# Split output weights kept in device memory and loaded per expert, with the last two attention steps written out by hand

## The chip, the cores and the metric

The kernel runs on one core of one Trainium2 chip. The metric is the device time of one execution in microseconds (us), taken as the median of several executions of the same program.

## The reference, cut to what matters

```python
h = layernorm(emb + (graph @ emb) @ dense_w + dense_b) * gamma + beta   # 32 sequences of 128 tokens, D = 192
# attention of one sequence: 12 heads of 64; scores on 65 diagonals only (offsets -32..32),
# padded with zeros to 128 columns, softmax over all 128
band = Q . roll(K, -offset)                      # zero where the key lies outside the sequence
out  = softmax(pad(band)) @ V
h = h + out @ Wo + bo                            # Q, K, V from layernorm(h)
# two of eight experts for every token
logits = x @ Wr.T ; top2 ; weights = softmax(top2)        # x = layernorm(h)
y_e = gelu(x @ Wi[e].T + bi[e]) @ Wout[e].T + bo[e]       # 192 -> 768 -> 192
h = h + sum over the two chosen experts of weight * y_e   # 4096 tokens x 2
```

Products that must be exact in float32 are made of "high" and "low" parts: a value is rounded to the short format (`f32r`), the rounded part is subtracted from it, and the parts are multiplied one by one. Weights are split in this way on the chip.

## The kernel before, in words

The program has two parts that follow each other on all five engines. The order on every engine is the order of the code; engines wait for each other by semaphores. The attention part (`attention_part`) runs a loop over steps s = 0 to 31, one sequence in each, as a pipeline. In step s TensorE (`pe`) forms the scores of sequence s and the values of s and s - 1, turns the softmax of sequence s - 2 (`turn_prob`), weighs the values with it (`weigh`) and multiplies by Wo (`output`); every second step has the router (`turn_x2`, `router`) of a finished pair. Products go through a ring of three PSUM banks (`ring_order`), which ScalarE (`act`) and VectorE (`dve`) empty.

The diagonals of a sequence's scores are taken by a way through device memory: SyncE (`sp`) writes the scores to `shear` (`write_scores`, L273) and reads them back with a row step longer by one (`read_band`, L282) into `prob`. Then VectorE takes the maximum (`maximum`, L848), GpSimd (`pool`) subtracts it (L451), ScalarE takes the exponential (L613) and VectorE normalises (`normalise`, L857 to L867). All plain DMAs are issued by SyncE and stand in its queue in that order; GpSimd issues the indirect ones.

In every step the loop also prepares the experts' first weights: `load_raw`, `high_raw` (ScalarE), `low_raw` (GpSimd), `store_split` (L315) put the parts of Wi into the device tensor `w_up`. The output weights (`wout`) are only loaded behind the loop: eight `load_out` (L359) of 576 KB fill half of the tile `w_out`, ScalarE's `out_high` writes the high part beside it, VectorE's `out_low` (L961, L1533) makes the low part in place, and `out_split` counts it.

The routing is planned in six batches of token tiles: `choose` picks the experts, `rank` and `place` compute a slot for every token, and GpSimd's `scatter` (L471) writes weight and token number to `slots`, two indirect DMAs for each of the 32 sequences (`SCATTER_AT` says at which step). The last batches come behind the loop: after the last sequence's `residual2` (L877 to L883) stand `place`, the last router, a last `choose` and `place`, twenty small planning instructions, and the last scatters.

The expert part (`expert_part`) begins when all 64 scatters have landed (`fetched`). It goes through 71 tiles of 128 slots: SyncE loads the slots of a tile (`load_pair`, L1392), GpSimd gathers its token rows (`gather`, L1433), TensorE turns them (L1561), multiplies by Wi of the tile's expert (`up`, L1576), turns the activation (L1588) and multiplies by Wout (`down`, L1599); GpSimd adds the rows to the output with an accumulating indirect DMA (`add`, L1445). An add waits for the one two tiles before to land, and at a change of expert for the one just before. Gathers are issued six tiles ahead, in the same GpSimd order as the adds. The first weights of expert e (`load_up`) and the flag `ready(e)` are placed between the loads of slots in SyncE's order.

## Time and profile before

| | |
|---|---|
| median of 3 runs | 903.48 us (895.93 to 904.71) |
| the profiled execution | 902.5 us |
| its span, first to last instruction | 900.7 us |
| TensorE busy | 798.5 us, 89% of the span |
| VectorE, ScalarE, GpSimd busy | 62%, 48%, 53% |
| granted TensorE clock, mean | 0.962 of full speed |
| chain that ended last: TensorE, VectorE, DMA | 75%, 10%, 7% |

The profiled execution's time is 1.8 us more than its span. TensorE is busy nearly throughout the attention loop and nearly throughout the expert part; between 490 and 574 us, where the last sequences end and the routing is finished, it is not. "Granted clock" is the share of the full 2.4 GHz that TensorE was given; 0.50 is 1.2 GHz.

### The profile page before, as it was taken

The numbers are of one execution on the slowest core, as the hardware profiler recorded it, in microseconds if no ns is written. First come the engines' busy times: TensorE is split into PE (matmuls) and PEld (weight loads), VectorE is DVE, ScalarE is ACT, GpSimd is POOL, SyncE is SP. The second block draws the span as 40 slices with busy tenths as digits, with TensorE's granted clock in tenths as the row PEclk, the third lists the DMA queues.
The fourth block names the chain that finished last, engine by engine and source line by source line (L and its number), as shares of the span: only waits on it lengthen the run. The fifth ranks groups of instructions, "written<-read, shape, count | busy, mean of one in ns | idle before, by whom it ended". The sixth has DMA issues, their size and how long they took to land.

```text
span 900.7 us, 19641 instructions
## 1 busy us (share of the span) xinstructions
PE 798.5 (89%) x6264; PEld 740.2 (82%) x6264; DVE 560.3 (62%) x1435; ACT 436.3 (48%) x873; POOL 478.2 (53%) x466
## 2 busy tenths in 40 slices
PE   1387999999999999999989771599999999999995
PEld 1376999999899999989988671498999999999994
DVE  3644777776886778777764555755555555555553
ACT  3224555555565555555555433344444444444441
POOL 4455443554357555755353555446655565665543
PEclk9988999999999999999999885699999999999998
DMA  8114545554565657564565769468433333333210
GB/s 196 49 49 139 144 130 160 155 139 125 140 171 129 165 124 156 144 136 123 137 158 100 160 175 205 139 160 244 58 58 52 53 52 53 53 56 53 37 16 1
DMA packets 167099, 103.42 MB, mean 115 GB/s; under 512 B 76651, under 2 KB 154669, under 8 KB 167003
## 3 DMA queue, kind: packets, MB, share of 16 engines
q1 hardware_dynamic: 148874, 81.89, 36.5%
q0 software_dynamic: 17216, 17.92, 11.3%
q10 hardware_dynamic: 912, 2.36, 1.0%
q8 instruction: 57, 0.93, 0.5%
q14 instruction: 40, 0.32, 0.1%
HBM read 52.45 MB, written 51.28 MB: 115 GB/s over the span
## 4 chain that ended last, share of the span: by engine, by line
PE 75%; DVE 10%; DMA 7%; issue 3%; POOL 2%; ACT 1%; SPq 1%; DVEq 0%; POOLq 0%; ACTq 0%
PE ps_h L1576 14%; PE ps_y L1599 13%; PE ps_r L1131 10%; PE ps_o L1188 7%; PE ps_r L1139 5%; PE ps_hT L1588 5%; PE ps_s L1155 5%; PE ps_o L1180 4%; PE ps_r L1165 4%; PE ps_m L1110 2%; PE ps_m L1102 2%; DMA prob<-shear 2%; DMA shear<-score 2%; DMA w_dense<-in_dense_b 1%; PE ps_m L1207 1%
## 5 line engine op out<-in xcount | busy, mean ns | idle before, releaser
L1445 POOL DMA_INDIRECT out_rows<-ffn_yw,ffn_pair x71 | 112.0, 1577 | 117.3 <-DMA out_rows<-ffn_yw,ffn_pair 73.5
L1576 PE MATMUL ps_h<-w_in_all,ffn_xT 128*128 (+1 forms) x710 | 144.3, 349 | 0.6 <-issue 0.5
L1576 PEld LDWEIGHTS ps_h<-w_in_all,ffn_xT 128*128 128x128 f32 (+1 forms) x710 | 114.5, 191 | 18.2 <-issue 1.2
L1519 DVE TENSOR_TENSOR ffn_y_part<-ps_y,ffn_out_b 128x192 f32<-128x192 f32 x71 | 25.4, 358 | 131.9 <-PE ps_y L1599 131.9
L1483 ACT ACTIVATE ffn_hT_hi<-ps_hT 128x512 fp32r<-128x512 f32 (+1 forms) x142 | 62.0, 489 | 83.8 <-PE ps_hT L1588 82.6
L1475 ACT ACTIVATE ffn_h<-ps_h 128x768 f32<-128x768 f32 x71 | 57.8, 814 | 80.4 <-PE ps_h L1576 80.4
L451 POOL TENSOR_TENSOR prob<-prob,band_max 128x780 f32<-128x780 f32 x32 | 49.0, 1530 | 86.0 <-DVE band_max L852 85.9
L1433 POOL DMA_INDIRECT ffn_x<-x_rows,ffn_pair x71 | 77.2, 1087 | 30.7 <-issue 20.1
L1599 PE MATMUL ps_y<-w_out,ffn_hT_hi 128*128 x426 | 91.9, 351 | 0.7 <-ACT ffn_hT_hi L1483 0.7
L566 ACT ACTIVATE score<-ps_s 128x1024 f32<-128x1024 f32 x64 | 52.0, 812 | 82.1 <-PE ps_s L1155 82.1
L1139 PE MATMUL ps_r<-w_v,xT 128*128 128x384 f32 (+1 forms) x320 | 74.5, 363 | 0.9 <-DVE probT L770 0.9
L471 POOL DMA_INDIRECT slots<-entry,pos x64 | 65.0, 1015 | 18.6 <-issue 17.7
L1512 DVE TENSOR_TENSOR ffn_hT_lo<-ps_hT,ffn_hT_hi 128x512 fp32r<-128x512 f32 (+1 forms) x142 | 72.6, 554 | 2.8 <-ACT ffn_hT_hi L1483 0.7
L1131 PE MATMUL ps_r<-xT,w_q 128*128 128x256 f32 (+1 forms) x480 | 72.3, 299 | 2.0 <-DVE xT L831 2.0
L1188 PE MATMUL ps_o<-w_o,oT 128*128 128x192 f32 x384 | 72.1, 340 | 0.5 <-ACT oT L566 0.5
L1599 PEld LDWEIGHTS ps_y<-w_out,ffn_hT_hi 128*128 128x128 f32 x426 | 70.9, 188 | 1.0 <-issue 0.9
L1131 PE MATMUL ps_r<-xT,w_k 128*128 128x256 f32 (+1 forms) x480 | 67.5, 288 | 1.2 <-ACT v L566 1.2
L1131 PEld LDWEIGHTS ps_r<-xT,w_q 128*128 128x128 f32 (+1 forms) x480 | 63.3, 198 | 4.7 <-issue 4.7
L1188 PEld LDWEIGHTS ps_o<-w_o,oT 128*128 128x128 f32 x384 | 65.0, 198 | 0.8 <-ACT oT L566 0.8
L1131 PEld LDWEIGHTS ps_r<-xT,w_k 128*128 128x128 f32 (+1 forms) x480 | 61.4, 191 | 1.7 <-ACT v L566 1.5
L1599 PE MATMUL ps_y<-w_out,ffn_hT_lo 128*128 x426 | 61.4, 280 | 0.0
L1165 PE MATMUL ps_r<-ident,prob 128*128 128x128 f32 x384 | 58.1, 276 | 2.3 <-DVE qk_odd L770 2.3
(179 smaller groups left out, 1667.5 us busy)
## 6 DMA issues: line engine op xcount, KB each, us to landing
shear<-score SPq DMA_DIRECT2D x32, 768.0 KB, 4.8
prob<-shear SPq DMA_DIRECT2D x32, 390.0 KB, 4.3
w_in_all<-w_up SPq DMA_DIRECT2D x8, 1152.0 KB
w_out<-in_wout SPq DMA_DIRECT2D x8, 576.0 KB, 11.3
up_raw<-in_wi SPq DMA_DIRECT2D x8, 384.0 KB
w_up<-up_hi SPq DMA_DIRECT2D x8, 384.0 KB
w_up<-up_raw SPq DMA_DIRECT2D x8, 384.0 KB
w_up<-up_hi SPq DMA_DIRECT2D x16, 192.0 KB
```

Of the source, the lines that this page charges most:

```text
L471: pool.indirect_dma_start(slots, bass.IndirectOffsetOnAxis(ap=pos[:, c, n:n + 1], axis=0), entry[:, c, n, :], None).then_inc(scattered, 16)
L1131: mm = pe.matmul(bank[:, h * 2 * S:(h + 1) * 2 * S], w_split[m][0:n, cw, c0:c0 + P], xT[p % 3][0:n, cx, :], start=i == 0, stop=i == len(TE ...
L1139: mm = pe.matmul(bank[:, 0:A // 2], xT[p % 3][0:k, cx, j * S:(j + 1) * S], w_v[0:k, cw, half * (A // 2):(half + 1) * (A // 2)], start=i == ...
L1165: mm = pe.transpose(bank[:, (h % 4) * S:(h % 4 + 1) * S], prob[:, t % 3, h], ident[:])
L1188: mm = pe.matmul(ps_attn, oT[:, c, :], w_o[:, c, :], start=c == 0, stop=c == AC - 1)
L1433: pool.indirect_dma_start(x[k][:], None, x2_rows, bass.IndirectOffsetOnAxis(ap=token(t), axis=0), bounds_check=T - 1, oob_is_err=False).th ...
L1445: pool.indirect_dma_start(out, bass.IndirectOffsetOnAxis(ap=token(t), axis=0), yw[t % 3][:], None, bounds_check=T - 1, oob_is_err=False, c ...
L1475: act.activation(h[t % 2][:], ps_h[t % 2][:, 0:F], ACT.Gelu).then_inc(gelu_done, 1)
L1483: act.activation(hT_hi[:, c0:c1, :], ps_hT[:, c0 * P:c1 * P].rearrange("p (c s) -> p c s", s=P), ACT.Copy).then_inc(hT_high, 1)
L1512: dve.tensor_tensor(hT_lo[:, c0:c1, :], ps_hT[:, c0 * P:c1 * P].rearrange("p (c s) -> p c s", s=P), hT_hi[:, c0:c1, :].bitcast(f32), ALU.s ...
L1576: mm = pe.matmul(ps_h[t % 2][:, c0:c1], xT[k][0:n, cx, :], w_in[0:n, bass.ds(e, 1), cw, c0:c1].rearrange("p o f -> p (o f)"), start=i == 0 ...
L1599: mm = pe.matmul(ps_y[:, 0:n], hT[:, c, :], w_out[:, bass.ds(e, 1), c, 0:n].rearrange("p o n -> p (o n)"), start=c == 0 and hT is hT_hi, s ...
```

## The change

The output weights take the way of the first weights. At steps s = 4e (`OUT_AT`) SyncE loads `wout` of expert e into a raw tile (`load_down`, 576 KB); at step 4e + 1 ScalarE makes the high part (`high_down`), at 4e + 2 GpSimd subtracts it (`low_down`), and at 4e + 3 SyncE stores both parts to a new device tensor `w_down` (`store_down`, twice 576 KB). Behind the loop only expert 0 is loaded, `w_out` whole from `w_down` (1152 KB) and `w_in`. In the expert part `load_weights(e)` brings both weights of expert e (three DMAs, 1152 + 198 + 1152 KB) and SyncE's `ready(e - 1)` and nine `load_pair` follow each. `out_high`, `out_low`, `out_split` are gone.

The loops of all engines end at step 29 (`LOOP = B - 2`), and steps 30 and 31 are written out together with what followed them: the scores of both sequences come first, and the operations on ScalarE, VectorE, GpSimd and SyncE are put in another order. Eight scatters of steps 22 to 27 are issued two sequences at a time in steps 22 to 25, and the scatters of sequences 20 to 31 lie behind the loop.

```diff
-LAST_STEP = B + 3
+LOOP = B - 2
+OUT_AT = {4 * e: e for e in range(NE)}
-SCATTER_AT = {**{n + 14: (n,) for n in range(14)}, 28: (14, 15), 29: (16, 17), 30: (18, 19), 31: (20, 21)}
+SCATTER_AT = {**{n + 14: (n,) for n in range(8)}, 22: (8, 9), 23: (10, 11), 24: (12, 13), 25: (14, 15),
+              28: (16, 17), 29: (18, 19)}
 # SyncE
+            def load_down(e):
+                if e:
+                    sp.wait_ge(down_out, 32 * e)
+                sp.dma_start(down_raw[:], dram["wout"][e].rearrange("(c p) n -> p c n", p=P)).then_inc(down_in, 16)
+            def store_down(e):
+                sp.wait_ge(down_lo_done, e + 1)
+                sp.dma_start(w_down[e, :, :, 0:D], down_hi[:].bitcast(f32)).then_inc(down_out, 16)
+                sp.dma_start(w_down[e, :, :, D:2 * D], down_raw[:]).then_inc(down_out, 16)
+            write_scores(B - 2)
+            store_h2(NP - 3)
+            load_raw(RAW_AT[B - 2])
+            store_x2(NP - 3)
+            write_scores(B - 1)
+            read_band(B - 2)
+            read_band(B - 1)
...
 # GpSimd
+            def low_down(e):
+                pool.wait_ge(down_hi_done, e + 1)
+                pool.tensor_tensor(down_raw[:], down_raw[:], down_hi[:].bitcast(f32), ALU.subtract).then_inc(down_lo_done, 1)
...
-            for n in range(22, 26):
+            for n in range(22, 25):
                 scatter(n)
             rstd2_(NP - 1)
-            for n in range(26, B):
+            for n in range(25, B):
                 scatter(n)
 # VectorE behind the loop, the first operations
+            maximum(B - 3)
+            turned(B - 4, 1)
+            norm2(NP - 3)
+            normalise(B - 3)
+            values(B - 2, 0)
+            place(IN_STEPS - 1, True, False)
+            residual2(B - 4)
+            values(B - 1, 0)
+            turned(B - 3, 1)
+            maximum(B - 2)
+            place(IN_STEPS - 1, False, True)
+            take_logits(NP - 3)
+            residual2(B - 3)
+            normalise(B - 2)
             maximum(B - 1)
...
 # expert part, SyncE
+            for e in range(2, NE):
+                load_weights(e)
+                ready(e - 1)
+                for t in range(9 * e - 2, 9 * e + 7):
+                    load_pair(t)
 # expert part, VectorE
-            for e in range(1, 5):
-                out_low(e)
             for t in range(AHEAD):
                 low(t)
-            for e in range(5, NE):
-                out_low(e)
```

SyncE's queue from the scores of step 31 to the expert part, before; `shear` is the way of the diagonals, `out_rows` and `x_rows` are the finished rows of a pair:

```order
L273 DMA shear<-score 1536x1x128
L282 DMA prob<-shear 128x12x65
L315 DMA w_up<-up_hi 64x768 x2
L315 DMA w_up<-up_raw 64x768
...
L294 DMA x_rows<-x 128x2x192
L295 DMA x_rows<-x 128x2x64
L359 DMA w_out<-in_wout 128x6x192 x2
L365 DMA w_in_all<-w_up 128x3x768
L367 DMA w_in_all<-w_up 66x768
L359 DMA w_out<-in_wout 128x6x192 x6
L288 DMA out_rows<-h 128x2x192
```

The same queue in the changed kernel, from the scores of step 30:

```order
L282 DMA shear<-score 1536x1x128
L297 DMA out_rows<-h 128x2x192
L311 DMA up_raw<-in_wi 64x768
...
L304 DMA x_rows<-x 128x2x64
L282 DMA shear<-score 1536x1x128
L291 DMA prob<-shear 128x12x65 x2
L324 DMA w_up<-up_hi 64x768 x2
...
L363 DMA w_down<-down_hi 768x1x192
L364 DMA w_down<-down_raw 768x1x192
L372 DMA w_out<-w_down 128x2304
L378 DMA w_in_all<-w_up 128x3x768
L380 DMA w_in_all<-w_up 66x768
```

Both writes of scores now stand ahead of both reads of bands, and one weight load of expert 0 stands where eight loads of `wout` were.

GpSimd from the subtraction of sequence 29's maximum to the last scatter, before; `prob<-prob,band_max` is that subtraction, `up_raw` the split of the first weights, `rstd` the last step of a layernorm, `slots` the scatter:

```order
L451 TENSOR_TENSOR prob<-prob,band_max_1 128x12x65
L471 DMA slots<-entry,pos 33920x2 x4
L451 TENSOR_TENSOR prob<-prob,band_max_0 128x12x65
L456 TENSOR_TENSOR up_raw<-up_raw,up_hi 65x768
L471 DMA slots<-entry,pos 33920x2 x4
L461 TENSOR_SCALAR ve<-mv 128x2
L463 TENSOR_TENSOR rstd<-ve,minus_half 128x2
L451 TENSOR_TENSOR prob<-prob,band_max_1 128x12x65
L471 DMA slots<-entry,pos 33920x2 x8
L461 TENSOR_SCALAR ve<-mv 128x2
L463 TENSOR_TENSOR rstd<-ve,minus_half 128x2
L471 DMA slots<-entry,pos 33920x2 x12
```

The same stretch in the changed kernel:

```order
L474 TENSOR_TENSOR prob<-prob,band_max_1 128x12x65
L484 TENSOR_TENSOR down_raw<-down_raw,down_hi 128x1152
L498 DMA slots<-entry,pos 33920x2 x4
L474 TENSOR_TENSOR prob<-prob,band_max_0 128x12x65
L479 TENSOR_TENSOR up_raw<-up_raw,up_hi 65x768
L488 TENSOR_SCALAR ve<-mv 128x2
L490 TENSOR_TENSOR rstd<-ve,minus_half 128x2
L474 TENSOR_TENSOR prob<-prob,band_max_1 128x12x65
L498 DMA slots<-entry,pos 33920x2 x6
L488 TENSOR_SCALAR ve<-mv 128x2
L490 TENSOR_TENSOR rstd<-ve,minus_half 128x2
L498 DMA slots<-entry,pos 33920x2 x14
```

The scatters between the last two subtractions are gone, and 14 scatters instead of 12 stand behind the last `rstd`.

## Rows read from the trace of the kernel before

**Rows 1.** Busy time by stretch: from:to, us, each engine (count), PEclk, DMA share, GB/s.
```profile
100.00:480.00 380.00, 375.14 (x3353) 346.51 (x3351) 276.46 (x667) 215.41 (x403) 200.09 (x204) 1.00 0.57 141
...
592.00:594.00 2.00, 2.00 (x16) 1.76 (x13) 1.90 (x7) 0.87 (x2) 0.13 (x1) 1.00 1.09 349
640.00:880.00 240.00, 240.00 (x1639) 227.18 (x1638) 133.89 (x381) 114.98 (x275) 141.86 (x107) 1.00 0.31 48
```

**Rows 2.** TensorE in order of time: start, us, line, tiles, idle before and releaser.
```profile
469.18 0.66 PE L1165 MATMUL ps_r<-ident,prob 128*128 128x128 f32 x4 [2.31 <-DVE qk_odd L770]
...
569.54 0.45 PE L1561 MATMUL ps_xT<-ident,ffn_x 128*128 128x128 f32 x1 [21.42 <-DMA ffn_x<-x_rows,ffn_pair]
...
583.21 2.01 PE L1576 MATMUL ps_h<-w_in_all,ffn_xT 128*128 x10
...
587.60 2.01 PE L1576 MATMUL ps_h<-w_in_all,ffn_xT 128*128 x10
...
617.11 0.33 PE L1561 MATMUL ps_xT<-ident,ffn_x 128*128 128x128 f32 x1 [1.15 <-DMA ffn_x<-x_rows,ffn_pair]
```

**Rows 3.** Chain of waits, 450 to 620 us: start, us, what.
```profile
456.95 8.53 DMA prob<-shear
...
493.73 9.19 DMA shear<-score
502.93 6.56 DMA prob<-shear
509.51 0.98 DVE band_max L848
...
521.68 0.98 DVE band_max L848
...
556.15 6.37 DMA slots<-entry,pos
...
567.83 4.30 DMA ffn_x<-x_rows,ffn_pair
...
609.81 7.26 DMA ffn_x<-x_rows,ffn_pair
```

**Rows 4.** Groups of instructions by form, whole run: count, busy us, mean ns, idle before.
```profile
L451 POOL TENSOR_TENSOR prob<-prob,band_max 128x780 f32<-128x780 f32 x32 | 49.0, 1530 | 86.0 <-DVE band_max L852 85.9
...
L456 POOL TENSOR_TENSOR up_raw<-up_raw,up_hi 128x768 fp32r<-128x768 f32 x8 | 14.7, 1831 | 0.0
...
L566 ACT ACTIVATE w_out<-w_out 128x1152 fp32r<-128x1152 f32 x8 | 9.3, 1159 | 4.4 <-DMA w_out<-in_wout 4.4
```

**Rows 5.** SyncE's DMA issues in order of time, step 28.
```profile
465.75 0.56 SPq L273 DMA_DIRECT2D shear<-score  x1
...
470.87 0.36 SPq L282 DMA_DIRECT2D prob<-shear  x1
```

**Rows 6.** VectorE in order of time, 508 to 576 us.
```profile
514.85 0.96 DVE L867 TENSOR_TENSOR prob<-prob,r_denom 128x780 f32<-128x780 f32 x1
...
539.54 0.18 DVE L883 BATCH_NORM_AGGREGATE mv<-stats 128x2 f32<-128x6 f32 x1
...
565.17 5.21 DVE L1533 TENSOR_TENSOR w_out<-w_out 128x1152 fp32r<-128x1152 f32 x4
```

**Rows 7.** GpSimd in order of time, 536 to 604 us.
```profile
541.43 1.06 POOL L471 DMA_INDIRECT slots<-entry,pos  x1 [0.59 <-DVE entry L956]
...
556.15 0.97 POOL L471 DMA_INDIRECT slots<-entry,pos  x1 [0.30 <-issue]
...
567.83 2.17 POOL L1433 DMA_INDIRECT ffn_x<-x_rows,ffn_pair  x1 [0.31 <-DMA ffn_pair<-slots]
570.31 1.00 POOL L1433 DMA_INDIRECT ffn_x<-x_rows,ffn_pair  x1 [0.30 <-issue]
...
593.87 1.59 POOL L1445 DMA_INDIRECT out_rows<-ffn_yw,ffn_pair  x1 [4.51 <-DMA out_rows<-ffn_yw,ffn_pair]
```

**Rows 8.** Issue to landing of the scatters to slots, 200 to 440 us.
```profile
DMA to landing us min/median/max: 2.6/5.6/8.3
```

More of the change, by code:

```diff
@@ L59, in ring_order @@
         order += [x for x in row if x]
+    order += [("turn", B - 4, i) for i in range(3)] + [("v", B - 2, 0), ("v", B - 2, 1), ("v", B - 1, 0)]
+    order += [("turn", B - 3, i) for i in range(3)] + [("v", B - 1, 1)]
+    order += [("turn", t, i) for t in (B - 2, B - 1) for i in range(3)]
     return {x: i for i, x in enumerate(order)}
@@ L219, in attention_part @@
         scattered = sem("scattered")
-        out_raw, out_hi = [sem(f"out_raw{e}") for e in range(NE)], sem("out_hi")
+        down_in, down_hi_done, down_lo_done, down_out = (
+            sem("down_in"), sem("down_hi_done"), sem("down_lo_done"), sem("down_out"))
         plan = sem("plan")
@@ L367, in load_up @@
                 sp.dma_start(w_in_all[0:66, e, 3].bitcast(f32), w_up[e, 3, 0:66]).then_inc(weights_in[e], 16)
-            for s in range(B):
+            for s in range(LOOP):
                 p, odd = s // 2, s % 2
@@ L525, in gpsimd_part @@
             assert made[0] == ALL_MADE, made[0]
-            for s in range(B):
+            for s in range(LOOP):
                 p, odd = s // 2, s % 2
@@ L554, in gpsimd_part @@
                         scatter(n)
+            rstd2_(NP - 3)
+            subtract_max(B - 3)
+            low_down(NE - 1)
+            for n in range(20, 22):
+                scatter(n)
+            subtract_max(B - 2)
+            low_raw(RAW_AT[B - 2])
             rstd2_(NP - 2)
             subtract_max(B - 1)
-            for n in range(22, 26):
+            for n in range(22, 25):
                 scatter(n)
             rstd2_(NP - 1)
-            for n in range(26, B):
+            for n in range(25, B):
                 scatter(n)
@@ L682, in scalar_part @@
                 qk(0, j)
-            for s in range(B):
+            for s in range(LOOP):
                 p, t, odd = s // 2, s - 2, s % 2
@@ L747, in scalar_part @@
                     high_raw(RAW_AT[s])
+                if s - 1 in OUT_AT:
+                    high_down(OUT_AT[s - 1])
+            scores(B - 2, 0)
+            turned(B - 4, 0)
+            scores(B - 2, 1)
+            turned(B - 4, 2)
+            scores(B - 1, 0)
+            scores(B - 1, 1)
+            exps(B - 3)
+            values(B - 2, 1)
+            exp_gap(IN_STEPS - 1)
+            fill(B - 3)
+            o_t(B - 4, 0)
+            o_t(B - 4, 1)
+            high_raw(RAW_AT[B - 2])
+            turned(B - 3, 0)
+            turned(B - 3, 2)
+            values(B - 1, 1)
+            x2_t(NP - 3)
+            o_t(B - 3, 0)
+            o_t(B - 3, 1)
+            exps(B - 2)
+            fill(B - 2)
             turned(B - 2, 0)
@@ L986, in vector_part @@
             x_parts(1)
-            for s in range(B):
+            for s in range(LOOP):
                 p, t, odd = s // 2, s - 2, s % 2
@@ L1237, in tensor_part @@
             pe.wait_ge(late_in, 32)
-            for s in range(B):
+            for s in range(LOOP):
                 p, t, odd = s // 2, s - 2, s % 2
@@ L1310, in tensor_part @@
                         values(s, 1)
+            scores(B - 2, 0)
+            turn_prob(B - 4, 0)
+            scores(B - 2, 1)
+            turn_prob(B - 4, 1)
+            turn_prob(B - 4, 2)
+            scores(B - 1, 0)
+            values(B - 2, 0)
+            scores(B - 1, 1)
+            for u in range(3):
+                weigh(B - 4, u)
+            values(B - 2, 1)
+            rank(IN_STEPS - 1, NP - 4)
+            output(B - 4)
+            values(B - 1, 0)
+            for u in range(3):
+                turn_prob(B - 3, u)
+            values(B - 1, 1)
+            turn_x2(NP - 3, NP, IN_STEPS)
+            for u in range(3):
+                weigh(B - 3, u)
+            router(NP - 3)
+            output(B - 3)
             for u in range(3):
                 turn_prob(B - 2, u)
-            turn_x2(NP - 2, NP, IN_STEPS)
             for u in range(3):
                 weigh(B - 2, u)
+            turn_x2(NP - 2, NP, IN_STEPS)
+            output(B - 2)
             router(NP - 2)
-            output(B - 2)
             for u in range(3):
```

116 lines of the change are left out of this document (47 added, 69 removed).

## The prediction

> **What bounds the kernel now.** I read the busy time by stretch first, then TensorE in order of time, then the chain of waits through the place where TensorE is idle, and last GpSimd and VectorE there. In the loop TensorE is busy for 375.14 of 380 us and in the expert part for 240 of 240 us [rows 1]; what other engines do there costs nothing as long as it doesn't make TensorE wait. A tile of the expert part takes 587.60 - 583.21 = 4.39 us, all of it TensorE [rows 2]. The time that can be won lies between: TensorE waits 21.42 us in one piece for the first gathered rows [rows 2]. The chain through that gap reads backwards: the gather of the second tile (4.30 us), the last scatter to `slots`, 6.37 us from its issue to its landing, before it GpSimd's train of scatters, before that the last sequences, whose diagonals come late: the scores of step 30 take 9.19 us to be written and 6.56 us to be read back [rows 3]. So the reader should see a chain of small steps, not a busy engine.
>
> The trace is of one execution of 902.5 us (span 900.7, 1.8 us around it), 1.0 us under the median of 903.48. The three runs differ by 9 us among themselves, about 1%; less than 1% can't be told from no change.
>
> **Loop, steps 0 to 29.** ScalarE gets eight copies of 1.16 us, the same instruction as today's behind the loop [rows 4]. GpSimd gets eight subtractions of 128x1152: by the one of 128x768 (1.83 us) 1.5 times that, 2.75 us, by the one of 128x780 (1.53 us) 2.26 us [rows 4]; I take 2.75, since the operand types are nearer. GpSimd is busy for 200.09 and ScalarE for 215.41 of 380 us [rows 1], so 22 us more on GpSimd and 9 on ScalarE over the loop find room. They are not free where an engine runs in order: ScalarE's copy waits for a load issued a step earlier, and behind it stand the evictions of the next scores; GpSimd's stands behind four scatters in steps 22 and ahead of the next subtraction of a maximum. One step's delay is taken up because the softmax has a whole step until it is turned.
>
> The DMAs matter more. Each expert adds a load of 0.59 MB and stores of 1.18 MB to SyncE's queue every fourth step. At the 349 GB/s seen with whole weights [rows 1] the stores take 3.4 us, at half that rate 6.8. They stand right in front of the next write of scores, which takes 470.87 - 465.75 = 5.1 us today in a step of that kind [rows 5]. What a late band costs is seen once: the read that took 8.53 us [rows 3] ended in a wait of 2.31 us of TensorE for VectorE [rows 2]. Elsewhere nothing of the kind waits, so a delay of some 3 us is mostly absorbed. With seven such stores in the loop I put the loop at +2 us; bounds are -2.3 (the scatters are gone from steps 26 and 27, and that wait with them) and 7 x 2.31 = +16.
>
> **Steps 30 and 31 and the end of the attention.** The scores of both sequences are now formed at once, but the band of step 30 goes the same way as before, and its read now stands behind the write of step 31's scores, 0.79 MB or 2.3 us at 349 GB/s, of which I count 1.3 since load and store of other tiles left its neighbourhood. It lands at about 510.8 instead of 509.5 [rows 3]. From that maximum to the end of its normalising are 515.81 - 509.51 = 6.3 us [rows 3, 6]. In the new order the next maximum, of step 31, follows there, at 517.1; before it came at 521.68 [rows 3], 4.6 us later, because sequence 29's output and a placing stood in between. From it to the last `residual2` were 539.72 - 521.68 = 18.0 us [rows 3, 6]; I add 1.1 because the turning of sequence 30 is no longer done beforehand. Term: -3.5 us. Bounds: if the write of step 30's scores took 5.1 as in step 28 instead of 9.19 [rows 3, 5], another -4.1, to -7.6; if the read takes 8.53 as in step 27 [rows 3] and the whole 2.3 us of the write are added, -0.5.
>
> **Scatters.** Before, 12 stand behind the last `rstd`, (556.15 - 541.43) / 11 = 1.34 us apart [rows 7]. Now there are 14: +2.7. The first of them no longer waits for the last but one placing, 0.59 us [rows 7]: -0.6. Term +2.1. So of the 3.5 us gained ahead of it, GpSimd gives back more than half; the last placing, which needs the last router, still comes well before its scatters. The last scatter lands 6.37 us after its issue while the loads of `wout` and of expert 1 run; now expert 0's weights have long landed and nothing runs. Other scatters landed in 2.6 to 8.3 us, in the middle 5.6, beside the loop's DMAs [rows 8]; the lowest is the nearest to an idle queue, I take 3.0. Term -3.4 us, bounds -0.8 and -3.8.
>
> The Trainium skill (DMA: Bandwidth & Descriptors, section Anatomy of one DMA — SWDGE (gpsimd) path) gives about 2.0 us of fixed cost for such a DMA. No scatter in the rows is as short; by it the estimate would come to 898.5.
>
> **Start of the expert part.** Four `out_low` of VectorE, 5.21 us [rows 6], ran beside the gathers, and the gather issued in that time took 2.17 us instead of the 1.00 of the next [rows 7]; it is the one in the chain. The subtractions are gone: -1.2 us, at least 0. The other three had the first tile's work for cover.
>
> **Weights during the expert part.** Before, 1.38 MB for each expert came there, now 2.56 MB for experts 1 to 7, 7.3 us each at 349 GB/s. SyncE puts nine slot loads after each, which keeps it from being one burst. None comes too late: nine tiles take 39.5 us. But the gathers share the DMA engines. While weights came, an add waited 4.51 us for the one before it [rows 7], a gather took 7.26 us [rows 3], and TensorE lost 1.15 us [rows 2]. I expect that loss to come twice, +1 us; bounds are -1.15 and the rival below.
>
> **Sum.** +2 - 3.5 + 2.1 - 3.4 - 1.2 + 1 = -3.0 us; 902.5 - 3.0 = **899.5 us**, and by the median half a microsecond more. This is within 1% of no change.
>
> **Rivals.** *The tail pays in full (faster).* If the bands of steps 27 and 30 come as quickly as in undisturbed steps, the loop gives -2.3, the tail -7.6, the landing -3.8 and the expert part -1.15: with +2.1 and -1.2 that is -14, so 888.5. For it speaks that these slow DMAs all lie where scatters and stores meet, and the scatters were moved; against it that the stores of step 29, ahead of step 30's write, are the same. 25%.
>
> *The weights starve the gathers (slower).* Two adds are in flight, so GpSimd's pace is half a landing; above 2 x 4.39 = 8.8 us a landing it is slower than TensorE, and the lead of six tiles drains. 7.26 us [rows 3] is already near. Priced by the row: a gather caught in a load comes 7.26 - 4.39 = 2.9 us late, 7 x 2.9 = 20 us if each load does it, in place of 1: 918; for two in three 912. For it: twice the bytes, in rows of 9 KB of a partition. Against it: three experts' weights came in one piece before and cost 1.15 us. 12%.
>
> The Trainium skill (DMA: Bandwidth & Descriptors, section SWDGE vs HWDGE vs iDMA) says that an SDMA engine goes round between the queues; a gather then waits for a portion of weights at each turn. The 7.26 us agree; it speaks against this change and gives this rival its mechanism.
>
> *The stores hold up the scores (slower).* If each of seven stores makes the next band late as in step 27, +16 for +2: 913.5. TensorE waiting for VectorE in steps 5, 9, ... 29 would show it. 6%.
>
> *The new order doesn't shorten the tail:* the band of step 30 is all that counts and the last `residual2` stays at 539.7; then 903, inside my range, with 10%. That leaves 47% for the forecast itself.
>
> **Range and chances.** 889 to 912 reaches to the faster rival and to the slower ones' lower part. Over 1% faster: the faster rival and a little of the forecast's edge, 0.27; within 1%: 0.55; slower: 0.18.
>
> **What would show it.** In the changed kernel's profile: the last `residual2` some 2 us earlier than 539.7 (loop and tail together); 14 scatters in a row, the last landing about 3 us after its issue; the second gather's issue 1.0 us long; TensorE's first wait for gathered rows still about 20 us; the DMA share between 570 and 650 us higher than now, waits of TensorE for `ffn_x` of 2 us together. I am wrong if TensorE waits repeatedly in the loop in steps after a store, if gathers delay tiles all the way to the last load of weights, or if the band of step 30 comes before 505 us.

## The result, and the profile after

The change makes the kernel slower: 913.42 us in the median of four runs (911.09 to 914.91) beside 900.11 us for the kernel before; the ratio is 1.0127, 95% interval 1.0089 to 1.0165. In a second comparison it was 1.0118 (1.0079 to 1.0157). The prediction, 899.5 us with a range to 912, was wrong, and on the wrong side of no change.

The profiled execution took 912.72 us (span 910.9). The places where time went and came from are read in the order in which the prediction spoke of them. First the loop, in TensorE's score products of the even pairs (the last figures are the start of the first and of the last product; the last belongs to sequence 29), before and after:

```profile
L1155 PE MATMUL ps_s<-qk_even x384: 272/272/374, 51.9 to 480.5; 64*128 64x128 f32 x192
```

```profile
L1217 PE MATMUL ps_s<-qk_even x384: 272/272/374, 49.5 to 482.5; 64*128 64x128 f32 x192
```

From 428.6 us it has become 433.0 us. The stretch of the loop by busy time, the answer to [rows 1]:

```profile
100.00:480.00 380.00, 370.77 (x3308) 341.36 (x3307) 287.11 (x660) 217.68 (x404) 218.25 (x212) 1.00 0.68 172
```

TensorE is busy for 370.77 us where it was for 375.14, at the same full clock; GpSimd has 18 us more work, and the DMA share has gone from 0.57 to 0.68. What TensorE waited for between 100 and 490 us (us in total, times, longest), the two longest of each, before and after; `qk_odd` stands for the work that follows a late band, `x` for the normalised rows that VectorE makes:

```profile
PE ps_r L1165 <- DVE qk_odd L770: 2.3, 1, 2.3
PE ps_m L1120 <- DVE x L770: 1.1, 2, 0.9
```

```profile
PE ps_m L1182 <- DVE x L824: 5.6, 5, 1.5
PE ps_r L1227 <- DVE qk_odd L824: 3.7, 3, 1.8
```

The waits for `x` grew by more, 4.5 us, than those behind late bands, 1.4 us. Behind the loop, from the last scores of sequence 29 to the last `residual2`, and then to the first gathered rows, VectorE, GpSimd and TensorE answer to [rows 6], [rows 7] and [rows 2]; the chain of waits answers to [rows 3] (start, us, what):

```profile
537.34 0.18 DVE L937 BATCH_NORM_AGGREGATE mv<-stats 128x2 f32<-128x6 f32 x1
```

```profile
504.23 10.34 DMA prob<-shear
...
555.90 4.97 DMA slots<-entry,pos
587.35 8.17 DMA ffn_pair<-slots
598.97 8.42 DMA ffn_pair<-slots
610.83 10.28 DMA ffn_pair<-slots
624.54 10.13 DMA ffn_pair<-slots
```

```profile
566.00 1.01 POOL L1512 DMA_INDIRECT ffn_x<-x_rows,ffn_pair  x1 [0.31 <-DMA ffn_pair<-slots]
```

The last `residual2` came 2.2 us earlier than before although the loop ended later: 54.8 us behind the scores of sequence 29 instead of 59.0. The maxima of steps 30 and 31 on VectorE, which stood at 509.51 and 521.68 us [rows 3], did not come earlier:

```profile
514.59 0.97 DVE L902 TENSOR_REDUCE band_max<-prob 128x12 f32<-128x780 f32 x1 [3.55 <-DMA prob<-shear]
...
522.57 0.96 DVE L902 TENSOR_REDUCE band_max<-prob 128x12 f32<-128x780 f32 x1
```

The last scatter landed 4.97 us after its issue (6.37 before), and the second gather's issue took 1.01 us (2.17 before). Its rows reached TensorE no sooner, 4.7 us after the issue began for 4.35 before (572.18 - 567.83 us in the kernel before):

```profile
570.72 0.48 PE L1631 MATMUL ps_xT<-ident,ffn_x 128*128 128x128 f32 x1 [2.28 <-DMA ffn_x<-x_rows,ffn_pair]
```

Then the expert part. Before, the chain ran mostly through TensorE there, with one gather of 7.26 us [rows 3]; now it runs through loads of slots that take 8 to 10 us each. TensorE in order of time, with the idle time ahead of it and what ended it:

```profile
567.78 0.45 PE L1631 MATMUL ps_xT<-ident,ffn_x 128*128 128x128 f32 x1 [21.40 <-DMA ffn_x<-x_rows,ffn_pair]
...
605.75 0.33 PE L1631 MATMUL ps_xT<-ident,ffn_x 128*128 128x128 f32 x1 [3.00 <-DMA ffn_x<-x_rows,ffn_pair]
...
619.69 0.47 PE L1631 MATMUL ps_xT<-ident,ffn_x 128*128 128x128 f32 x1 [4.89 <-DMA ffn_x<-x_rows,ffn_pair]
...
658.56 0.33 PE L1631 MATMUL ps_xT<-ident,ffn_x 128*128 128x128 f32 x1 [1.27 <-DMA ffn_x<-x_rows,ffn_pair]
```

The long wait is as long as in [rows 2]; but the later one of 1.15 us has become three, 9.16 us. Busy time of the first 100 us behind the first `up` (engines, then granted clock, DMA share, GB/s):

```profile
572.00:592.00 20.00, 19.52 (x109) 17.68 (x109) 7.41 (x21) 8.84 (x19) 5.31 (x5) 0.79 0.88 272
592.00:612.00 20.00, 17.00 (x115) 15.86 (x114) 9.75 (x28) 8.54 (x20) 8.33 (x7) 1.00 0.73 199
612.00:632.00 20.00, 15.11 (x88) 14.22 (x87) 7.46 (x21) 6.24 (x15) 10.16 (x8) 0.83 0.90 269
632.00:652.00 20.00, 20.00 (x139) 18.87 (x138) 11.12 (x33) 9.50 (x24) 10.84 (x9) 1.00 0.79 203
652.00:672.00 20.00, 18.73 (x130) 17.52 (x128) 10.82 (x31) 8.54 (x20) 12.92 (x10) 1.00 0.69 174
```

Besides the idle time the third stretch shows a granted clock of 0.83: part of it, around the wait of 4.89 us, ran at 1.2 GHz. By an estimate from these rows the waits are some 8 us of the longer expert part (9.16 - 1.15) and the clock some 3 (0.17 of 20 us). From the first `up` to the last `down` this execution took 327.9 us, before 316.2 (up L1576 from 573.4, down L1599 to 889.6). The account of the two profiled spans is then: start -2.4 (the first score product came at 49.5 to 53.1 us in the profiles of all kernels here), loop +4.4, tail -4.2, from `residual2` to the first `up` +0.7, expert part +11.7 us: 10.2 us together.

### The profile page after: what moved, and what is told of

Same layout as the page of the kernel before. It is cut to its first block, busy times and chain, and to the rows that moved or that the text cites. A ratio compares the mean times of both kernels' runs of the same rounds, so it can differ in the third digit from the quotient of the medians.

```text
span 910.9 us, 19661 instructions
## 1 busy us (share of the span) xinstructions
PE 797.2 (88%) x6264; PEld 737.0 (81%) x6264; DVE 569.1 (62%) x1427; ACT 435.4 (48%) x873; POOL 497.1 (55%) x474
## 4 chain that ended last, share of the span: by engine, by line
PE 59%; DVE 12%; DMA 11%; POOL 6%; issue 6%; SPq 4%; ACT 1%; POOLq 0%; DVEq 0%
PE ps_y L1669 11%; PE ps_h L1646 10%; PE ps_r L1193 8%; PE ps_o L1250 5%; DMA ffn_pair<-slots 4%; PE ps_r L1201 4%; PE ps_hT L1658 4%; PE ps_s L1217 4%; PE ps_o L1242 3%; PE ps_r L1227 3%; POOL slots L498 3%; DMA prob<-shear 2%; PE ps_m L1172 2%; PE ps_m L1164 2%; SPq L1474 1%
## 5 line engine op out<-in xcount | busy, mean ns | idle before, releaser
L1669 PE MATMUL ps_y<-w_out,ffn_hT_hi 128*128 x426 | 93.9, 356 | 0.7 <-ACT ffn_hT_hi L1562 0.7
L1512 POOL DMA_INDIRECT ffn_x<-x_rows,ffn_pair x71 | 75.0, 1056 | 30.8 <-issue 20.4
L498 POOL DMA_INDIRECT slots<-entry,pos x64 | 64.8, 1013 | 18.6 <-issue 18.4
L1669 PEld LDWEIGHTS ps_y<-w_out,ffn_hT_hi 128*128 128x128 f32 x426 | 72.8, 191 | 1.0 <-issue 0.9
L1250 PE MATMUL ps_o<-w_o,oT 128*128 128x192 f32 x384 | 69.1, 330 | 2.7 <-ACT oT L602 2.7
L1250 PEld LDWEIGHTS ps_o<-w_o,oT 128*128 128x128 f32 x384 | 61.7, 190 | 3.3 <-ACT oT L602 3.3
```

The costliest lines, as they stand in the source:

```text
L498: pool.indirect_dma_start(slots, bass.IndirectOffsetOnAxis(ap=pos[:, c, n:n + 1], axis=0), entry[:, c, n, :], None).then_inc(scattered, 16)
L1250: mm = pe.matmul(ps_attn, oT[:, c, :], w_o[:, c, :], start=c == 0, stop=c == AC - 1)
L1512: pool.indirect_dma_start(x[k][:], None, x2_rows, bass.IndirectOffsetOnAxis(ap=token(t), axis=0), bounds_check=T - 1, oob_is_err=False).th ...
L1669: mm = pe.matmul(ps_y[:, 0:n], hT[:, c, :], w_out[:, bass.ds(e, 1), c, 0:n].rearrange("p o n -> p (o n)"), start=c == 0 and hT is hT_hi, s ...
```

## The experiments

Four stretches are used below. **Loop**: first to last score product of the even pairs. **Tail**: from there to the last `residual2`. **Link**: from there to the first `up`. **Expert**: first `up` to last `down`. They come from one profiled execution of each kernel; the ratio, to the kernel before on the same chip, is over all runs and carries the verdict.

| kernel | median us | ratio, 95% | loop | tail | link | expert |
|---|---|---|---|---|---|---|
| before | 900.11 | 1 | 428.6 | 59.0 | 33.9 | 316.2 |
| before_again | 901.56 | one run | 427.1 | 55.8 | 37.0 | 317.2 |
| after | 913.42 | 1.0127 (1.0089-1.0165) | 433.0 | 54.8 | 34.6 | 327.9 |
| after_again | 912.07 | 1.0118 (1.0079-1.0157) | 433.9 | 54.2 | 34.9 | 320.5 |
| tail_only | 904.97 | 1.0040 (1.0004-1.0076) | 432.9 | 55.1 | 37.1 | 315.2 |
| weights_only | 917.26 | 1.0178 (1.0130-1.0225) | 433.4 | 58.8 | 32.5 | 322.5 |
| loop_no_dma | 906.41 | 1.0074 (1.0037-1.0112) | 429.8 | 54.7 | 34.6 | 322.6 |
| loop_no_split | 911.40 | 1.0119 (1.0057-1.0181) | 433.5 | 53.8 | 34.6 | 323.1 |
| own_queue | 913.81 | 1.0100 (1.0061-1.0139) | 435.5 | 57.6 | 34.5 | 320.5 |
| half_bytes | 906.29 | 1.0017 (0.9983-1.0050) | 437.5 | 55.9 | 35.3 | 314.8 |
| pairs_first | 911.09 | 1.0073 (1.0041-1.0105) | 434.2 | 54.6 | 34.8 | 319.7 |
| out_in_tail | 930.72 | 1.0269 (1.0237-1.0302) | 437.6 | 56.9 | 59.8 | 314.5 |
| spread_paced | 910.65 | 1.0105 (1.0068-1.0141) | 433.0 | 58.7 | 34.3 | 321.1 |
| tail_spread | 901.35 | 1.0025 (1.0000-1.0051) | 427.2 | 54.6 | 35.8 | 316.6 |
| short_rows | 903.61 | 1.0025 (0.9991-1.0058) | 434.1 | 54.7 | 34.3 | 317.1 |
| wide_store | 902.35 | 1.0003 (0.9976-1.0030) | 432.3 | 54.6 | 33.9 | 316.2 |
| wide_store_spread | 903.92 | 1.0019 (0.9989-1.0049) | 434.8 | 55.3 | 33.8 | 316.6 |
| quiet | 902.03 | 1.0001 (0.9969-1.0034) | 431.4 | 56.2 | 34.1 | 315.9 |

The median of the kernel before moved between 900.1 and 905.1 us from one group of runs to the next, so medians of different groups are not to be compared; the ratios are. The same kernel's parts vary too: the expert part of the changed kernel was 327.9 us in one execution and 320.5 in another, so the first comparison above shows its worst stretch at its worst. It was expected at 322 to 328 in `after_again`, and missed.

The edits are shown cut to the lines that do it; waits and counts that follow from them are left out.

**The two halves apart.** `tail_only` has the written-out steps, with `wout` loaded and split as before; `weights_only` has the weights by way of device memory, with the old steps 30 and 31.

> The last two steps are written out as in the changed kernel, with its scatters, but the output weights come and are split as before. Theory (the parts add up, and the tail alone is a gain): the loop as before, scores of step 30 at about 492.5 us; the last residual2 about 6 us earlier behind them, so at 533 to 534; 14 scatters for 12 (+2); the last landing as before, 6.4 us, since wout is loaded beside it; the expert part as before, 327 to 328 us from its first up to the end. Together 895 to 897 us, 0.5% under the kernel before. Rival (the scatters that now stand in pairs in steps 22 to 25 cost the loop its 4 us, not the weights): scores of step 30 at 496 to 497 us and a time of 900.

> The output weights go through device memory as in the changed kernel, steps 30 and 31 and the tail stand as before, with before's scatters. Theory (the weights carry both losses): the loop about 4 us later, the expert part about 11 us longer, the last scatter landing some 1 to 2 us sooner; together 912 to 917 us. Rival (the loss in the loop comes from the scatters' new steps): the loop as before and only the expert part longer, 908 to 911 us.

The weights carry the loss: alone they cost 1.8%. The tail alone is no gain either, 0.4% slower, so the theory of `tail_only` fails: its 55.1 us are shorter than the old tail's, but its loop was longer, as its rival has it, and its link 37.1 us with `wout` loading beside the last scatters (33.9 and 37.0 in the two profiles of the kernel before). The two losses add up to more than the 1.2 to 1.3% of the whole change; why is not shown.

**The loop.** `loop_no_dma` leaves out the loads and stores of experts 1 to 7, `loop_no_split` the copies and subtractions.

```diff
 # loop_no_dma
-                if e:
-                    sp.wait_ge(down_out, 32 * e)
-                sp.dma_start(down_raw[:], ...
+                if e == 0:
+                    sp.dma_start(down_raw[:], ...
...
             def store_down(e):
                 if e:
+                    return
...
 # loop_no_split, SyncE
-                sp.dma_start(w_down[e, :, :, 0:D], down_hi[:].bitcast(f32)).then_inc(down_out, 16)
+                sp.dma_start(w_down[e, :, :, 0:D], down_raw[:]).then_inc(down_out, 16)
...
 # loop_no_split, GpSimd
-                    if s - 2 in OUT_AT:
-                        low_down(OUT_AT[s - 2])
...
 # loop_no_split, ScalarE
-                if s - 1 in OUT_AT:
-                    high_down(OUT_AT[s - 1])
```

> The changed kernel without the loads and stores of the output weights of experts 1 to 7 in the loop (all experts take expert 0's rows from device memory, so the output is that of other weights); the copies of ScalarE and the subtractions of GpSimd stay. If the transfers delay the bands: scores of step 30 back to 492 to 493 us, no wait of TensorE over 1 us for qk_odd, some 4 us off the time: 909. If the eight subtractions on GpSimd delay the maxima and the rstd: scores of step 30 stay at 496 to 497 and the time at 913.

> The changed kernel without the eight copies and subtractions in the loop; the raw rows are stored twice, so the transfers stay as they are and the output is that of wrong low halves. If the transfers delay the bands: scores of step 30 stay at 496 to 497 us, time 913. If GpSimd's subtractions do: 492 to 493 us, time 909.

Without the transfers the loop took 429.8 us and half a per cent of the time came back, though the intervals of the two ratios overlap; without ScalarE's and GpSimd's work it stayed at 433.5. So in these single profiles it is taking out the transfers, not the engines' work, that shortens the loop. The waits say that it is not the transfers alone: without them TensorE's waits behind late bands fall from 3.7 to 0.4 us and those for `x` stay at 4.6; without the engines' work those for `x` fall from 5.6 to 1.5 us, but the loop is no shorter (there is a new wait of 2.0 us for ScalarE).

**The expert part: queue, bytes, place.** In the expectations of this group the expert part is counted to the end of the kernel, 11 us more than in the table. `own_queue` issues the weights from ScalarE; `half_bytes` leaves out the output weights of experts 1 to 7; `pairs_first` puts all weights behind the 71 loads of slots; `out_in_tail` loads all output weights behind the attention's last bands.

```diff
 # own_queue, ScalarE: load_weights with act.dma_start
+            weights_at = {0: 1, 2: 2, 5: 3, 8: 4, 11: 5, 14: 6, 17: 7}
+                if t in weights_at:
+                    load_weights(weights_at[t])
 # half_bytes
-                sp.dma_start(w_out[:, e].bitcast(f32), dram["w_down"][e]).then_inc(weights_in[e], 16)
 # out_in_tail, behind load_up(0)
+            for e in range(1, NE):
+                load_out(e)
+            for e in (1, 2):
+                load_up(e)
```

> The changed kernel with the weights of experts 1 to 7 issued by ScalarE instead of SyncE in the expert part, at about the same times, so that no load of slots stands behind weights in one queue. Theory A (the loads of slots queue behind the weights and hold up the gathers): the waits of TensorE for gathered rows after the start fall from 9.2 us to about 1, the expert part from 339 to 328 us, time 902. Theory B (the weights share the DMA engines, and the first adds, which are issued one after the other has landed, take 9 us each instead of 7.5): the same waits, 336 to 341 us, time 912 to 914.

> The changed kernel without the loads of the output weights of experts 1 to 7 in the expert part (all experts use expert 0's, so the output is that of other weights): 1.38 MB for each expert instead of 2.56, as in the kernel before, at the same places in SyncE's queue. Theory A (slots queue behind weights): the queue is shorter too, so about half of the loss returns: 333 us, time 907. Theory B (bytes beside the first adds): most of the loss returns, expert part 328 to 332 us, waits after the start under 3 us, time 903 to 906. If neither the bytes nor the queue is the cause: 339 us and 913.

> The changed kernel with all 71 loads of slots first in SyncE's queue and the weights of experts 1 to 7 behind them, from about 635 us on instead of 575 us: the same bytes, beside later adds. The inputs give tiles only to experts 0, 6 and 7 (31, 32 and 2 tiles), so no tile waits for them. Theory B (the loss lies with the first adds, while TensorE has no lead): the wait of 4.9 us and the adds' first stretch go back, expert part 327 to 331 us, time 901 to 905. Theory A says the same of the slots. Rival C (weights cost a little wherever they run, by bandwidth): the waits only move to 640 to 690 us, 336 us or more, time 911 to 913.

> The changed kernel with the output weights of experts 1 to 7 and all weights of experts 1 and 2 loaded behind those of expert 0, from about 516 us on, while the scatters run and the DMA engines moved 18 GB/s; the expert part loads only the input weights of experts 3 to 7, 1.38 MB each. Theory B: the expert part falls to 326 to 329 us, the scatters' train keeps its pace of 1.3 us, its last landing stays at 5 us since the loads are done by 550 us; time 900 to 903. Rival D (the loads hold up the stores of x2 and the last scatters, as in the kernel before): the last landing 6 us or more and up(0) 2 to 3 us later, time 904 to 906. If the weights were not the cause of the longer expert part: 913.

Theory A falls: with a queue of their own the loads of slots were still slow, and the time stayed 1.0% over the kernel before (TensorE's waits fell to 2.8 us, but they were 3.0 in `after_again` too). The loads of slots from 572 to 662 us, in the kernel before, in `own_queue` and in `short_rows`, which comes below (count, KB each, median us from issue to landing):

```profile
ffn_pair<-slots SPq DMA_DIRECT2D x64, 1.0 KB, 1.8
```

```profile
ffn_pair<-slots SPq DMA_DIRECT2D x62, 1.0 KB, 6.3
```

```profile
ffn_pair<-slots SPq DMA_DIRECT2D x54, 1.0 KB, 2.6
```

So these small loads are held up by the weights even from another queue. The Trainium skill (DMA: Bandwidth & Descriptors, Issuing engines are not separate DMA queues) says that issuing from several engines saves only the time of issue; the run agrees. Without the output weights the whole loss of the expert part is gone (314.8 us). `pairs_first` bears theory B out in part only: the wait of 4.9 us is gone (four waits, 2.4 us together) and its expert part, 330.8 us to the end of the kernel, is just within B's range, but the ratio is 1.0073. It moved the transfers to 655 to 705 us, where TensorE has its lead, and lost time there again, with the DMA engines full:

```profile
655.00:675.00 20.00, 20.00 (x137) 18.75 (x137) 11.05 (x32) 9.43 (x24) 10.56 (x8) 1.00 1.06 357
675.00:705.00 30.00, 27.49 (x181) 25.03 (x180) 14.75 (x42) 12.95 (x31) 15.86 (x12) 1.00 1.03 335
```

`out_in_tail` shortened the expert part as theory B said and lost everything ahead of it, by rival D's mechanism at ten times its price. SyncE's issues there (start, us):

```profile
535.00 4.02 SPq L372 DMA_DIRECT2D w_out<-w_down  x7
539.13 0.38 SPq L378 DMA_DIRECT2D w_in_all<-w_up  x1
539.55 14.14 SPq L380 DMA_DIRECT2D w_in_all<-w_up  x1
553.80 1.42 SPq L378 DMA_DIRECT2D w_in_all<-w_up  x1
555.28 16.63 SPq L380 DMA_DIRECT2D w_in_all<-w_up  x1
```

Behind eight transfers of 1.18 MB an issue of SyncE takes 14 us, and another two later 17; the store of the last pair's rows, on which the gathers depend, comes behind them in SyncE's order. The link grew from 34 to 60 us.

**Pace and scatters.** The scatters of sequences 8 to 11 go back to one sequence a step, with the new weights and paced loads (`spread_paced`) and with the old weights (`tail_spread`); the two kernels once more beside them.

```diff
-SCATTER_AT = {**{n + 14: (n,) for n in range(8)}, 22: (8, 9), 23: (10, 11), 24: (12, 13), 25: (14, 15),
-              28: (16, 17), 29: (18, 19)}
+SCATTER_AT = {**{n + 14: (n,) for n in range(12)}, 26: (12, 13), 27: (14, 15), 28: (16, 17), 29: (18, 19)}
 # spread_paced, expert part
+                sp.wait_ge(h_mm, 4 * e)
                 load_weights(e)
```

> The changed kernel with two edits: the scatters of sequences 8 to 11 one sequence a step again (12 to 15 in pairs in steps 26 and 27), and the weights of expert e loaded only once TensorE has done the up products of 4e tiles, one expert every four tiles, the loads of slots between them. The inputs give no tile to an expert other than 0 before the 32nd. Theory: in the loop the wait of TensorE in step 25 for the late band goes, and from the first scores to the last of sequence 29 it takes 430 to 433 us (433 to 438 in the five profiles of this loop so far); in the expert part, from the first up to the last down, 315 to 318 us (320 to 328 with unpaced weights, 314.8 with half the bytes). Time 902 to 905. Rival (bytes cost the same wherever they run): expert part 320 us or more. Rival (scatters don't matter, the transfers of the weights alone make the bands late): the loop at 434 to 437.

> The kernel with only the tail written out, and the scatters of sequences 8 to 11 one sequence a step again. Theory (four scatters in each of steps 22 to 25 made the band of step 24 late): the loop from the first scores to the last of sequence 29 falls from 432.9 us to 428 to 430, the wait of 3.34 us of TensorE goes; time 898 to 901, a little under the kernel before. Rival (the loop's length only varies from run to run): 432 to 434 us and 904.

> The changed kernel once more beside the others: 911 to 915 us; the loop 433 to 438 us from the first scores to the last of sequence 29, the expert part 322 to 328 us from the first up to the last down.

> The kernel before once more, to see how much its parts vary from one profiled execution to another: the loop 427 to 431 us (428.6 in the first profile), the expert part 315 to 318 us (316.2).

Pacing did not help: 321.1 us with one expert's load at a time, as the first rival has it, so it is not that several loads come together. The scatters stay open: `tail_spread` lost the wait of 3.34 us that `tail_only` had in step 25 and 5.7 us of its loop, but its ratio, 1.0025 (1.0000 to 1.0051), is no gain over the kernel before, and with the new weights the same edit left the loop at 433.0.

**The form of the transfers.** An own queue, another place and another pace had not removed the loss, leaving the loads out had; the length of their pieces was still to be tried. A load of `w_out` moves 9.2 KB in a row for each partition; the page's count of DMA packets by size shows them. Before, after, and in `wide_store`, below:

```profile
DMA packets 167099, 103.42 MB, mean 115 GB/s; under 512 B 76651, under 2 KB 154669, under 8 KB 167003
```

```profile
DMA packets 180793, 122.28 MB, mean 134 GB/s; under 512 B 77034, under 2 KB 167340, under 8 KB 179674
```

```profile
DMA packets 181946, 122.30 MB, mean 136 GB/s; under 512 B 77162, under 2 KB 167468, under 8 KB 181850
```

Packets of 8 KB or more: 96 before, 1119 after (eight experts of 128 rows among them), 96 in `wide_store`.

```diff
 # short_rows, expert part
-                sp.dma_start(w_out[:, e].bitcast(f32), dram["w_down"][e]).then_inc(weights_in[e], 16)
+                for c in range(FC):
+                    sp.dma_start(w_out[:, e, c].bitcast(f32), dram["w_down"][e, :, c]).then_inc(weights_in[e], 16)
 # wide_store
-    dram["w_down"] = nc.dram_tensor("w_down", (NE, P, FC, 2 * D), f32, kind="Internal").ap()
+    dram["w_down"] = nc.dram_tensor("w_down", (NE, 2, P, FC, D), f32, kind="Internal").ap()
-                sp.dma_start(w_out[:, e].bitcast(f32), dram["w_down"][e]).then_inc(weights_in[e], 16)
+                for k in range(2):
+                    sp.dma_start(w_out[:, e, :, k * D:(k + 1) * D].bitcast(f32), dram["w_down"][e, k]
+                                 ).then_inc(weights_in[e], 16)
```

> The changed kernel with the output weights of experts 1 to 7 loaded in the expert part as six transfers each, one per group of 128 rows of F: pieces of 1.5 KB per partition instead of one of 9.2 KB, the same bytes from the same place. Theory A (the number of bytes beside the adds and gathers counts): expert part from the first up to the last down 320 to 328 us, time 911 to 914. Theory B (long pieces hold an engine up, so that a gather or an add waits longer behind them): 315 to 318 us, the waits of TensorE after the start under 2 us, time 904 to 906. The loop as before in either, 433 to 438 us.

> The changed kernel with another layout of the split weights in device memory: high and low halves apart, so that a store writes 4.6 KB in a row for each partition instead of six pieces of 768 bytes, and a load fetches pieces of 768 bytes. Theory (the many small pieces of the stores make the bands of the loop late): the loop from the first scores to the last of sequence 29 falls from 433 to 438 us to 429 to 432. Rival (the bytes of load and store count): 433 to 438. In the expert part, by theory A of the run with short rows 320 us or more, by theory B 315 to 318. Time 913 if neither, 909 if the loop alone, 900 to 903 if both.

> The same layout, and the scatters of sequences 8 to 11 one a step. If small pieces and scatters are what delays the bands and long pieces what delays gathers: loop 427 to 430 us, expert part 315 to 318, the end of the attention part 4 us shorter than before, time 896 to 899, under the kernel before by 0.3%. If bytes count in both: loop 433, expert part 320 or more, time 910.

Theory B of these runs holds: the same bytes in pieces of 1.5 KB or 768 bytes leave the expert part at 316 to 317 us, as before, and bring the ratio from 1.012 to 1.0025 and 1.0003. TensorE's waits for gathered rows between 590 and 720 us, in the changed kernel, `short_rows` and `wide_store` (us in total, times, longest):

```profile
PE ps_xT L1631 <- DMA ffn_x<-x_rows,ffn_pair: 9.2, 3, 4.9
```

```profile
PE ps_xT L1632 <- DMA ffn_x<-x_rows,ffn_pair: 0.8, 1, 0.8
```

```profile
PE ps_xT L1634 <- DMA ffn_x<-x_rows,ffn_pair: 1.5, 1, 1.5
```

And the stretches of `short_rows` that answer to the five of the changed kernel:

```profile
575.00:595.00 20.00, 19.53 (x109) 17.69 (x108) 7.19 (x21) 8.64 (x19) 5.10 (x5) 0.79 0.82 235
595.00:615.00 20.00, 19.15 (x129) 17.79 (x127) 11.07 (x33) 9.42 (x22) 11.06 (x9) 1.00 0.87 229
615.00:635.00 20.00, 20.00 (x140) 19.05 (x139) 10.79 (x31) 9.67 (x23) 13.26 (x11) 1.00 0.81 188
635.00:655.00 20.00, 20.00 (x139) 18.82 (x138) 11.79 (x34) 9.30 (x22) 12.64 (x10) 1.00 0.95 270
655.00:675.00 20.00, 20.00 (x140) 19.06 (x140) 10.42 (x31) 9.67 (x23) 11.56 (x9) 1.00 0.88 224
```

The DMA engines are at least as full as in the changed kernel, and TensorE waits for 0.8 us only: how full they are was not the cause. Over all profiles, eight with the long pieces in the expert part have 319.7 to 327.9 us there, ten without them 314.5 to 317.2. TensorE's waits for gathered rows between 590 and 720 us go with it: 2.4 to 9.2 us in the eight, the more the longer the part, and 0 to 2.0 in nine of the ten (in the tenth, `out_in_tail`, that stretch holds the start).

In the loop the layout made no difference (432.3 and 434.8), so the rival holds there: small pieces of the stores are not the cause, and `wide_store_spread` missed its 896 to 899 us. One more run, `quiet`, has the layout of `wide_store` and moved the transfers of the loop behind the landing of the step's band.

```diff
+                        sp.wait_ge(band_in[s % 3], 16 * (s // 3 + 1))
                         load_down(OUT_AT[s])
+                        sp.wait_ge(band_in[s % 3], 16 * (s // 3 + 1))
                         store_down(OUT_AT[s - 3])
```

> The kernel with the other layout of the split weights, and SyncE waits for the band of the step to land before it issues the load of an output weight behind it, and the same ahead of the stores. Theory (what lengthens the loop is that these transfers run beside the read of a band, and the waits for them of the maxima): the loop from the first scores to the last of sequence 29 falls from 432 to 435 us to 428 to 430, as in the kernel before, and the time to 897 to 900, 0.4% under the kernel before. Rival (they only run beside the next write of scores or the next band instead): 432 to 436, time 902 to 904. The expert part 315 to 318 us in either.

431.4 us lies between the theory's figure and the rival's, and the time did not move. Thirteen profiles with the transfers in the loop have 431.4 to 437.6 us, five without them 427.1 to 432.9: 5 us between the means. The 432.9 are those of `tail_only`, which has the scatters in pairs and none of these transfers, so the two groups overlap. What makes the loop longer stays open.

## Why the prediction was wrong, point by point

**Weights during the expert part: the step that failed.** The prediction took the loss of 1.15 us twice, +1 us, because "three experts' weights came in one piece before and cost 1.15 us". That row was of loads in pieces of 3 KB; what the change adds are pieces of 9.2 KB. They cost 4 to 12 us in the profiles, and taking them away took 0.9% to 1.2% off the ratio, nearly the whole loss. The rival of starved gathers, with 12%, had the place, the sign and the size (912 to 918), and named the rows of 9 KB, but priced it by the number of loads; the same bytes in short pieces, in two or more loads for each expert instead of one, cost nothing measurable. The waits were also not one at each load, but one to five in a profile, and in the first profile a part of the loss is the clock at 0.83 around the longest.

The rival named the gathers; the rows point to the loads of slots, which the gathers need. From 572 to 662 us a gather landed in 7.4 us in the median in the changed kernel and in 6.3 in `short_rows`, hardly a difference, and in 7.7 in `quiet`, which lost nothing; the loads of slots show one (6.3 against 2.6 and 1.8 us above). The chain from 500 to 660 us runs through them for 25.2% of it, some 40 us; in `short_rows`, from 560 to 660 us, for 1.7%. That a small load waits behind long pieces at the DMA engines is argued, not shown; the runs show that the length decides and that queue and fill don't. The Trainium skill (DMA: Bandwidth & Descriptors, SWDGE vs HWDGE vs iDMA) says that an engine changes between its queues only at the end of a packet, and prefers packets of at most 4096 bytes; pieces of 3 KB, 1.5 KB and 768 bytes without loss and of 9.2 KB with it agree.

**Loop, +2 us.** It was mis-sized: +4.4 in the first pair of profiles, about 5 in the mean, within the bounds of -2.3 and 16. The mechanism, late bands beside the transfers, is one part: TensorE waited behind late bands in steps 17, 25 and 29, 0.8 to 1.8 us each, and `loop_no_dma` took most of that away. The longer waits, those for `x`, were not foreseen. The copies and subtractions were put at nothing; without them the loop is no shorter but these waits are gone, so what they cost is not settled. That the scatters in pairs might cost the loop was not priced, and isn't settled either.

**Steps 30, 31 and the end, -3.5 us.** 54.8 for 59.0 us, -4.2, in the first pair; fifteen profiles with the new tail have 55.4 us in the mean, three with the old one 57.9 (55.8 to 59.0): -2.5. The size was right, the way was not, so the agreement is in part luck. The prediction had the band of step 30 land at 510.8 us, the maximum of step 31 follow at 517.1, 4.6 us earlier than before, and 19.1 us from there to the last `residual2`. The read of that band took 10.34 us and ended at 514.59, the maximum came at 522.57, later than before, and from there it was 14.9 us. The gain lies behind the last maximum, where the prediction had put a loss of 1.1 us.

**Scatters, +2.1 us.** From the last `residual2` to the last issue 18.4 us for 16.4: +2.0, right.

**Landing of the last scatter, -3.4, and the second gather, -1.2 us.** The issue was 1.0 us, as said, but from the last scatter's issue to the first `up` only 1.2 us were won instead of 4.6, which is the other term that failed: 1.4 us by the landing and nothing by the gather, whose rows came no sooner for the shorter issue. With the DMA engines idle (a share of 0.01 from 555.9 to 560.9 us) the scatter still took 4.97 us (4.71 in the second profile of the changed kernel, 4.86 in `short_rows`), not the 3.0 taken from the lowest row.

```profile
540.00:560.00 20.00, 2.91 (x15) 2.29 (x13) 10.13 (x43) 0.80 (x2) 13.00 (x13) 0.50 0.10 18
```

The DMA share is 0.10 over the whole train of scatters. The 2.0 us that the Trainium skill (DMA: Bandwidth & Descriptors, Anatomy of one DMA — SWDGE (gpsimd) path) gives as the fixed cost of such a DMA lie further off still.

**The other rivals.** The tail did not pay in full; the stores' rival named steps 5, 9, ... 29, and TensorE waited behind late bands in three of these seven, 3.7 us together where the rival had 16.

No version beat the kernel before: `wide_store` and `quiet`, the changed kernel with short pieces, are equal to it (1.0003 and 1.0001): in their profiles the loop is some 4 us longer and the tail and the link some 3 us shorter than in the two of the kernel before.

## What to carry to other kernels

When a large load moves into a stretch that lives on many small DMAs, look at the length of its pieces in a row before its bytes: the layout in device memory can be chosen so that a partition's share comes in shorter pieces (0.8 to 3 KB were without loss here). A row that shows how a load was once hidden is evidence only for loads of the same form. And work that is taken out of the end into a loop is not free for being hidden: here the loop, which waits for small things on a way through device memory, gave back what the end had won. A term that comes out at the right size may have come another way; look at the times in between.

## What the runs showed of the hardware that was not expected

- The same 1.18 MB for each expert, with the DMA engines as full (a share of 0.69 to 0.90 in stretches of 20 us with the long pieces, 0.81 to 0.95 with short ones), cost 4 to 12 us in pieces of 9.2 KB and nothing measurable in pieces of 1.5 KB or 768 bytes.
- A load of 1 KB of slots landed 6.3 us after its issue beside pieces of 9.2 KB on another queue, and 1.8 to 2.6 us beside pieces of 3 and 1.5 KB on its own.
- An issue of SyncE took 14.14 us with eight transfers of 1.18 MB issued ahead of it, and 16.63 us with ten. In the kernel before, six issues of `wout` took 17.25 us together (from 529.94 us on) with only 2.6 MB ahead of them, so how much an issue has to have ahead of it to be slow is not shown.
- A scatter of 128 entries took 4.7 to 5.0 us to land with the DMA engines idle (a share of 0.01 in both profiles of the changed kernel); beside loads of weights 6.37, and 9.05 in the second profile of the kernel before.
